# Piece loads at even units, stores a unit later, PSUM banks by first write, four stacking DMAs on ScalarE: attention and gated recurrence on eight cores

## The chip, the cores and the metric

One Trainium2 chip, all 8 cores, one program on each, no traffic between them. The metric is the device time of the slowest core in microseconds, the median over several runs. TensorE (PE), VectorE (DVE), ScalarE (ACT), GpSimd (POOL) and SyncE (SP) each run their own stream of instructions in order; semaphores are all that ties them together.

## The reference

```python
x = x + attention(layernorm(x))          # x: 8 x 1024 x 512, 16 heads of 32, causal, softmax, out projection
x = x + recurrence(layernorm(x))
def recurrence(x):                        # scan over the 8 batch rows; the 1024 tokens are the scan's batch
    for xt in x:
        f = sigmoid(xt @ wf.T + c @ uf.T + bf)
        i = sigmoid(xt @ wi.T + c @ ui.T + bi)
        g = tanh(xt @ wc.T + c @ uc.T + bc)
        c = f * c + i * g
    return tanh(x @ wo.T + c @ uo.T + bo)
```

Inputs and outputs are fp32.

## The kernel before

**Sharing out.** Every core takes every eighth token as its queries (128 queries of each of the 8 batch rows) and computes keys and values for all 1024 tokens of every row. Matrices are split into a high and a low fp16 part, and a product is three passes (high*high, high*low, low*high). All matmuls of projections go through one helper, line 772.

**Groups and units.** A batch row has four groups of four heads: 32 groups, n = 0 to 31, each of 8 units, u = 0 to 7. A unit is one tile of 128 keys. `timeline()` writes one list of steps for all engines, and each engine runs the steps that have code for it, in that order. So a step that waits holds up everything that stands behind it on its engine. In unit u of group n PE computes the scores of tile u, the second factor of tile u-3, parts of the keys of group n+2, parts of the values of the next row, and the maxima of group n+1.

**Keys.** PE fills a PSUM bank (`keys`), ScalarE copies its high part to `kstage` (line 1065), DVE subtracts to get the low part (`keys_low`, line 1447), and SP copies `kstage` by 12 DMAs of 64 KB (line 646, "stacking") into `ks`: for each of four heads the high part twice and the low part once, 32 partitions each. PE waits for all of them (`k_stacked`) at the group's first maximum chunk (line 873), and ScalarE at the copy of the next group's keys.

**Maxima.** Six chunks a group, each a matmul (lines 873, 879) and a DVE pass (lines 1474, 1478). `max_parts` splits the four maxima into two fp16 parts (1488, 1489), PE turns them (`max_rows`, 889), ScalarE copies them to the shift rows (1084), and the next group's scores need that.

**Probabilities.** Scores go to two banks in turn; ScalarE takes two exponentials of each (1098, 1101), GpSimd subtracts for the low part (1288).

**Work banks.** Three PSUM banks serve keys, values_in, queries, turns and projections. `work_uses` numbers the uses in the order in which they finish, `bank_of` is that number modulo 3, and `take` makes PE wait until whoever reads the use three numbers earlier is done.

**Weight pieces.** The eight matrices of the recurrence come as 32 pieces of 256 KB. First DVE reduces each to its maximum (`piece_top`, line 1536, groups 0 to 11, at the units of TOPS_AT), with two slots: at `piece_top(i)` SP asks for piece i+2 (line 583). Then each is loaded again, split by ScalarE and DVE (`piece_high`, `piece_low`) and stored to `ff_dram` (line 669). Near the end `load_ff` brings the matrices back, 1 MB each (line 694).

**Normalisation.** Each batch row's token statistics (DVE, line 1336) go through DRAM and come back as a 1 MB broadcast (`moments_in`, line 631); four chunks of 512 KB are centered by GpSimd (1271), scaled by DVE (1428), split by ScalarE and GpSimd (1281). SP issues all DMAs of the kernel.

**Tail of a row.** `TAIL` puts the output projection and second norm of row b-1 into the units of the second and third group of row b: heads_turn (1, 2), project_out (1, 3), add_own (1, 5), ln2_turn (2, 3), each pair being (group in the row, unit).

Of the kernel before, what the change touches and what calls it, by code (L numbers as in the profile page):

```python
# [17 lines left out]
ALU = mybir.AluOpType  # L18
# [43 lines left out]

TOPS_AT, TOPS_SKIP, SPLITS_AT, SCALE_LATER = (1, 6, 7), ((1, 1), (2, 1)), (0, 6), 4
ROUNDS = ((0, 1), (1, 2), (2, 3), (3, 5))
MADE_SELECT, MADE_FIRST, MADE_SHIFTS, MADE_ONES, MADE_ZEROS, MADE_ALL = 11, 12, (13, 15, 16), 14, 17, 18

MAX_AT = {2: (0, 1), 3: (2,), 4: (3,), 5: (4, 5)}
FIRST_MAX_AT = {2: (0, 1), 3: (2, 3), 4: (4, 5)}
# [7 lines left out]
        "ln2_turn": (2, 3)}  # L76
STACK_QUERIES_AT = ((1, 0), (2, 0))

KEYS_AT = {0: ((0, 0), (0, 1)), 1: ((1, 0),), 2: ((1, 1),)}
# [6 lines left out]

THIRD_STATS_AT, THIRD_LATER, THIRD_CHUNKS_AT = (6, 7, 9, 10), 8, (17, 19, 25, 27)

# [4 lines left out]

ENDING = {(6, 0): (("load_ff", 0),), (4, 0): (("load_ff", 1),), (4, 3): tuple(("load_x2", b) for b in range(B - 2)),
          (3, 4): (("load_ff", 2),), (3, 5): (("output_x", 0),), (2, 0): (("output_x_copy", 0),),
          (2, 2): (("output_x", 1), ("output_x_copy", 1)), (2, 3): (("output_x", 2), ("output_x_copy", 2), ("load_x2", B - 2)),
          (2, 5): (("output_x", 3), ("output_x_copy", 3)), (1, 0): (("output_x", 4), ("output_x_copy", 4)),
          (1, 1): (("output_x", 5), ("output_x_copy", 5)), (1, 2): (("output_x", 6), ("output_x_copy", 6)), (1, 3): (("state_start",),), (1, 4): (("gate_x", 0, 0),),
# [30 lines left out]
def timeline():  # L129
# [3 lines left out]
    def add(*step):  # L133
        steps.append(step)
# [61 lines left out]
    for t in range(TT):  # L196
        if t:
            add("values_low", 0, t - 1)
        second_batch(t - TT)
        for part in range(2):  # L200
            add("values_in", 0, t, part)
        if t == TT - 1:
            add("max_rows", 0)
        if t == 0:
            add("token_stats", 1, 2)
            add("token_stats", 1, 3)
            add("token_moments", 1)
            add("moments_in", 1)
# [12 lines left out]
    tops, splits, lows = list(range(PIECES)), list(range(PIECES)), []  # L221
    for n in range(GROUPS):
        b, g = divmod(n, NG)
        for u in range(UNITS):
# [6 lines left out]
            if u == 6 and n + 1 < GROUPS:  # L231
                add("max_parts", n + 1)
            if n == 0:
                second_batch(u)
            for step in later.get(unit_index(n, u), ()):
                add(*step)


            maxima = [("max_chunk", n + 1, k) for k in MAX_AT.get(u, ())] if n + 1 < GROUPS else []
            if (n, u) == (GROUPS - 3, 3):  # L240

                add("keys_low", GROUPS - 1, 1)
            for step in maxima[:1]:
                add(*step)
# [11 lines left out]
            if u in (1, 3) and n + 2 < GROUPS and (n, u) != (GROUPS - 3, 3):  # L256
                add("keys_low", n + 2, u // 2)
            if u in (5, 7) and b + 1 < B:
                add("values_low", b + 1, 2 * g + u // 6)
# [4 lines left out]
            for stage, at in TAIL.items():  # L264
                if b and (g, u) == at:
                    add(stage, b - 1)
            if u >= LAG:
                add("values", n, u - LAG)
            elif n:
                add("values", n - 1, u - LAG + UNITS)  # L270
                if u == LAG - 1:
                    add("heads_copy", n - 1)
            if u == 7 and n + 1 < GROUPS:
                add("max_rows", n + 1)
            if lows:
                add("piece_low", lows.pop(0))
            if tops and u in TOPS_AT and (n, u) not in TOPS_SKIP:
                add("piece_top", tops.pop(0))
                if not tops:
                    add("piece_reduce")  # L280
                    scale_at = unit_index(n, u) + SCALE_LATER
            elif not tops and unit_index(n, u) == scale_at - SCALE_LATER + 1:
                add("piece_turn")
# [11 lines left out]

    last_tail = [(stage, B - 1) for stage in TAIL]

    def beside(t, count):
# [4 lines left out]
    for t in range(B):  # L303
# [5 lines left out]
        add("gate_c", t, 1)  # L309
        beside(t, 1)  # L310
        add("gate_x", t, 3)
# [4 lines left out]
        if t + 1 < B:  # L316
# [3 lines left out]
            beside(t, 1)  # L320
        beside(t, 1)
        if t == 0:
# [25 lines left out]
USE = work_uses()  # L348
FILLED_BY = list(USE)


def build(nc, a):
    with ExitStack() as ctx:
# [152 lines left out]
        def bank_of(use):  # L506
            return WORK + use % WORK_BANKS

# [45 lines left out]
        def _(sp):  # L554
# [79 lines left out]
            def keys_low(n, half):  # L634
# [28 lines left out]

            def piece_top(i):
                load_piece(i + 2)

            def piece_low(i):
                sp.wait_ge(piece_done, i + 1)
# [9 lines left out]

            def add_own(b):
# [3 lines left out]
            def ln2_turn(b):  # L683
                sp.wait_ge(turned_done, 2 * b + 2)
                sp.dma_start(x2_dram[b], turned[:, :, :, :].rearrange("p l e q -> p (l e q)")).then_inc(x2_stored, 16)

            def load_ff(part):
# [8 lines left out]
                if part == 0:  # L696
                    sp.wait_ge(scaled, chunk_index(B, 0))
                    load("wo", w_out2, w_out_loaded)
                    sp.wait_ge(work_ready, USE["keys", (B - 1) * NG - 1, 1] + 1)
                    sp.wait_ge(work_ready, USE["values_in", B - 2, TT - 1] + 1)  # L700
                    load("wf", w_gates[0], w_gates_loaded[0])
                    load("wi", w_gates[1], w_gates_loaded[1])
                    sp.wait_ge(work_ready, USE["queries", B - 1] + 1)
                    load("uf", u_gates[0], u_gates_loaded[0])
                if part == 1:
                    sp.wait_ge(work_ready, USE["values_in", B - 1, TT - 1] + 1)
                    load("ui", u_gates[1], u_gates_loaded[1])
                if part == 2:
                    sp.wait_ge(work_ready, USE["keys", GROUPS - 1, 1] + 1)
                    load("wc", w_gates[2], w_gates_loaded[2])  # L710
                    load("uc", u_gates[2], u_gates_loaded[2])
                    load("uo", u_out2, u_out_loaded)

# [13 lines left out]
            def output(b):  # L727
# [3 lines left out]
            run({"first_loads": first_loads, "first_low": first_low_, "weight_low": weight_low,  # L731
                 "second_loads": second_loads, "token_stats": token_stats, "token_moments": moments_out,
                 "moments_in": moments_in, "load_chunk": load_chunk, "keys_low": keys_low,
                 "queries_stack": queries_stack, "masks": masks, "piece_top": piece_top, "piece_low": piece_low,
                 "heads_norm": heads_norm, "add_own": add_own,
                 "ln2_turn": ln2_turn, "load_ff": load_ff, "load_x2": load_x2, "output": output})
            sp.wait_ge(out_stored, 16 * B)


        @block.tensor  # L740
        def _(pe):
            def take(use):

                if use < WORK_BANKS:
# [115 lines left out]
            def max_chunk(n, k):  # L860
# [147 lines left out]
        def _(act):  # L1008
# [78 lines left out]
            def scores(n, u):  # L1087
# [82 lines left out]
            def output(b):  # L1170
                act.wait_ge(pre_done, b + 1)
                if b >= 2:
# [4 lines left out]
                 "weight_split": weight_split, "chunk_high": chunk_high, "queries": queries, "keys": keys,  # L1177
                 "values_in": values_in, "max_rows": max_rows, "scores": scores, "heads_copy": heads_copy,
                 "heads_high": heads_high, "ln2_high": ln2_high, "heads_turn": heads_turn, "ln2_turn": ln2_turn,
# [133 lines left out]
        def _(dve):  # L1313
# [366 lines left out]
```

## Time and profile before

| | |
|---|---|
| median of 3 runs | 876.88 us (872.18 to 882.39) |
| profiled execution | 883.24 us |
| slowest core's span in it | 881.5 us (core 2; the others 861.0 to 877.6) |
| PE busy | 748.0 us, 85% |
| DVE, ACT, POOL busy | 534.8, 460.5, 380.2 us |
| mean granted PE clock | 0.949 to 0.964 over the cores |

The span is the time from the first to the last instruction of a core; 1.7 us of the profiled time lie around it. All rows below are of core 2. The first number of a row of the timeline is its start in us, the second its length; the engine "SPq" is SP issuing a DMA, and the length is that of the issue, not of the transfer. In brackets stands how long the engine had been idle, and whose work ended that. The groups begin, by the matmul of `max_rows` ahead of each, at 88.5 (0), 111.0 (1), 135.0 (2), 151.4 (3), 172.1 (4), 194.4 (5), 278.8 (9), 329.6 (11), 351.2 (12), 369.6 (13), 410.9 (15), 636.1 (27) and 661.7 us (28).

### The profile page before, as it was taken

What the parts mean: (1) busy time and instruction counts of PE and PEld (TensorE: products, weight loads), DVE (VectorE), ACT (ScalarE), POOL (GpSimd) and SP (SyncE); (2) the same over time, 40 slices, a digit from 0 to 9 for tenths busy, and PEclk for the clock granted to TensorE, in tenths of its full rate; (3) what the DMA queues carried; (4) which work ended last, traced back from release to release, by engine and by line L of the source; (5) the groups of instructions that cost most, each with busy time, mean ns of one, the idle gap of its engine ahead of it and who ended that gap; (6) DMA issues with size and microseconds to landing.
All of it is one profiled execution on the core that took longest, in us unless ns stands there. A gap on an engine that the chain in (4) does not pass through costs nothing.

```text
span 881.5 us, 21007 instructions; the slowest of 8 cores (861.0 to 881.5 us)
## 1 busy us (share of the span) xinstructions
PE 748.0 (85%) x8242; PEld 472.7 (54%) x8242; DVE 534.8 (61%) x1220; ACT 460.5 (52%) x940; POOL 380.2 (43%) x374
## 2 busy tenths in 40 slices
PE   1586979896899588989999998999969898999992
PEld 1252435453555254645555554555534568999991
DVE  6786947762876286668747866764634524344347
ACT  3323546553666265658757666865736653233223
POOL 5425626742765185457727745762323430000002
PEclk9979889998999699999999999999979999999997
DMA  8626265764468545656674655634554710300002
GB/s 255 199 66 192 59 183 140 180 156 139 106 172 181 125 109 166 162 183 170 211 220 113 195 139 166 192 106 125 188 170 131 238 56 14 122 2 2 2 3 96
DMA packets 74658, 119.71 MB, mean 136 GB/s; under 512 B 26176, under 2 KB 37440, under 8 KB 72512
## 3 DMA queue, kind: packets, MB, share of 16 engines
q1 hardware_dynamic: 74560, 118.37, 47.1%
q8 instruction: 66, 1.08, 0.6%
q14 instruction: 32, 0.26, 0.1%
HBM read 75.28 MB, written 14.74 MB: 102 GB/s over the span
## 4 chain that ended last, share of the span: by engine, by line
PE 47%; DVE 15%; SPq 12%; DMA 11%; issue 7%; POOL 5%; ACT 4%; DVEq 0%; ACTq 0%; POOLq 0%
PE ps L772 37%; SPq L646 9%; DMA piece<-in_w_ff 4%; PE ps L924 3%; PE ps L906 2%; PE ps L879 2%; DMA ks<-kstage 2%; POOL pt L1288 2%; DVE xt L1428 2%; DMA moments<-moments_dram 1%; DVE mparts L1489 1%; DVE kstage L1447 1%; POOL xn L1281 1%; DVE unmaxed L1474 1%; DMA moments_dram<-token_moments 1%
## 5 line engine op out<-in xcount | busy, mean ns | idle before, releaser
L1288 POOL TENSOR_TENSOR pt<-p,pt 128x512 f16<-128x512 f32 (+7 forms) x256 | 202.2, 798 | 285.9 <-ACT p L1101 285.5
L772 PE MATMUL ps<-xn,w_in 128*128 128x512 f16 (+1 forms) x1152 | 223.3, 342 | 2.0 <-DVE xn L1368 1.8
L1098 ACT ACTIVATE pt<-ps,exp_scale 128x512 f16<-128x512 f32 (+7 forms) x256 | 128.3, 501 | 143.9 <-PE ps L908 143.8
L772 PE MATMUL ps<-w_in,xn 128*128 128x512 f16 x768 | 191.4, 389 | 10.9 <-DVE kstage L1447 10.9
L1478 DVE CUSTOM_DVE_ANT_0 unmaxed<-ps,mask_q,mx_from 128x512 bf16<-128x512 f32 x128 | 95.1, 750 | 95.9 <-PE ps L879 94.0
L1101 ACT ACTIVATE p<-ps,exp_scale 128x512 f32<-128x512 f32 (+7 forms) x256 | 129.2, 505 | 14.7 <-POOL pt L1288 14.6
L772 PEld LDWEIGHTS ps<-xn,w_in 128*128 128x128 f16 x1152 | 92.3, 102 | 79.6 <-issue 18.2
L772 PEld LDWEIGHTS ps<-w_in,xn 128*128 128x128 f16 x768 | 73.5, 99 | 90.7 <-DVE kstage L1447 13.5
L924 PEld LDWEIGHTS ps<-v,pt 128*128 128x128 f16 x2048 | 93.2, 98 | 50.8 <-issue 6.3
L924 PE MATMUL ps<-v,pt 128*128 128x65 f16 x2048 | 105.3, 194 | 4.0 <-POOL pt L1288 3.9
L906 PE MATMUL ps<-qs,ks 128*128 128x128 f16 (+7 forms) x1024 | 79.3, 198 | 5.3 <-ACT qs L1084 3.9
L1447 DVE TENSOR_TENSOR kstage<-ps,kstage 128x512 f16<-128x512 f32 x64 | 43.9, 686 | 58.2 <-ACT kstage L1065 58.2
L1158 ACT ACTIVATE xs<-ps,gate_bias,gate_scale 128x128 f32<-128x128 f32 x96 | 36.9, 453 | 80.1 <-PE ps L772 80.1
L879 PE MATMUL ps<-ks,qs 96*128 96x512 f16 x128 | 49.7, 391 | 27.7 <-DVE mx_late L1474 26.3
L772 PE MATMUL ps<-v,xn 128*128 128x128 f16 x1152 | 68.4, 219 | 0.0
L772 PE MATMUL ps<-kstage,w_in 128*128 128x128 f16 x1152 | 68.2, 219 | 0.0
L772 PEld LDWEIGHTS ps<-v,xn 128*128 128x128 f16 x1152 | 65.3, 98 | 0.2
L772 PEld LDWEIGHTS ps<-kstage,w_in 128*128 128x128 f16 x1152 | 65.3, 98 | 0.2
L1271 POOL TENSOR_TENSOR xt<-xt,moments 128x1024 f32<-128x1024 f32 x25 | 59.8, 2392 | 12.1 <-DMA xt<-in_x_t 6.8
L906 PEld LDWEIGHTS ps<-qs,ks 128*128 128x128 f16 x1024 | 53.5, 98 | 20.5 <-ACT qs L1084 13.9
L1303 POOL TENSOR_TENSOR pt<-pt,xt 128x512 f32<-128x512 f32 x4 | 6.0, 1502 | 129.3 <-ACT xt L1174 129.3
L1078 ACT ACTIVATE v<-ps 128x512 f16<-128x512 f32 x64 | 39.1, 611 | 42.1 <-PE ps L772 41.5
(138 smaller groups left out, 973.4 us busy)
## 6 DMA issues: line engine op xcount, KB each, us to landing
ks<-kstage SPq DMA_DIRECT2D x384, 64.0 KB, 2.0
piece<-in_w_ff SPq DMA_DIRECT2D x64, 256.0 KB, 4.9
xt<-in_x_t SPq DMA_DIRECT2D x26, 512.0 KB, 5.2
xs<-in_x_nat SPq DMA_DIRECT2D x24, 512.0 KB, 6.9
ff_dram<-piece_parts SPq DMA_DIRECT2D x32, 256.0 KB, 4.1
moments<-moments_dram SPq DMA_DIRECT2D x7, 1024.0 KB, 7.1
pt<-in_x_nat SPq DMA_DIRECT2D x8, 512.0 KB, 8.9
xn<-ff_dram SPq DMA_DIRECT2D x4, 1024.0 KB, 10.3
```

The source lines that it names most:

```text
L646: sp.dma_start(ks_v[r * D:(r + 1) * D, n % K_SLOTS, h], kstage_v[h * D:(h + 1) * D, l]).then_inc(k_stacked, 16)
L772: last = nc.tensor.matmul(out, lhs(x, e), rhs(y, e), start=start and e == 0 and k == 0, stop=stop and e == EC - 1 and k == len(PASSES) - 1 ...
L879: nc.tensor.matmul(ps[:, MAXB + count % 2, :], qs[0:3 * D, b % 2, g, h, :], ks_v[0:3 * D, n % K_SLOTS, h, 0:HALF], start=True, stop=True). ...
L906: nc.tensor.matmul(bank[:, h, 0:NQ - u * OWN], ks_v[:, n % K_SLOTS, h, u * P:(u + 1) * P], qs[:, b % 2, g, h, u * OWN:NQ], start=h == 0, s ...
L924: last = nc.tensor.matmul(bank[:, h], pt_v[:, u, l, h, :], v_v[:, b % 2, u, g * HG + h, :], start=(u, h, l) == (0, 0, 0), stop=(u, h, l) = ...
L1078: nc.scalar.activation(v_v[:, b % 2, t, :, 0:D], work(use).rearrange("p (h d) -> p h d", h=H), ACT.Copy).then_inc(v_high, 1)
L1098: nc.scalar.activation(pt_v[:, u, 0, :, u * OWN:NQ], bank, ACT.Exp, scale=exp_scale[:, 0:1])
L1101: nc.scalar.activation(p32[:, count % 2, :, 0:columns], bank, ACT.Exp, scale=exp_scale[:, 0:1]).then_inc(exp_done, 1)
L1271: nc.gpsimd.tensor_tensor(chunk_at(b, e), chunk_at(b, e), moments_v[:, 0], ALU.subtract).then_inc(centered, 1)
L1288: nc.gpsimd.tensor_tensor(pt_v[:, u, 1, :, u * OWN:NQ], p32[:, count % 2, :, 0:NQ - u * OWN], pt_v[:, u, 0, :, u * OWN:NQ], ALU.subtract). ...
L1447: nc.vector.tensor_tensor(kstage_v[:, 1, cols], work(USE["keys", n, half]), kstage_v[:, 0, cols], ALU.subtract).then_inc(k_done, 1)
L1478: nc.vector.tensor_tensor_reduce(unmaxed[:, count % 2], ps[:, MAXB + count % 2, :], mask_q[:, 0:HALF], -1.0 / SHIFT_ROW, mx_from[:, h:h + ...
```

## The change

- `TOPS_AT` goes from units 1, 6, 7 to 1, 4, 7. SP asks for the next piece one unit after the reduction; stores of pieces, of x1 and x2 and of the token moments are issued a unit after the step that makes them. `a_unit_later` does this: it appends steps to the list of the next unit, behind that unit's scores.
- The third row's statistics and chunks move (units 9, 10 to 11, 12; chunks two units on). The turn and scale of the pieces' maximum come a unit later. Head 4's maximum chunk moves from unit 5 to unit 4.
- The eight loads of the recurrence's matrices, so far in three steps, are eight steps from group 25 to group 30.
- Banks are dealt in the order in which PE first writes them (`bank_order`).
- From group 2 on SP stacks only the two high copies (8 DMAs), and ScalarE issues the four DMAs of the low part, one unit later.
- `max_parts` first reduces the maxima a second time into PSUM (`kept`) and subtracts from there; PE waits for that subtraction before it writes that bank again.

```diff
-TOPS_AT, TOPS_SKIP, SPLITS_AT, SCALE_LATER = (1, 6, 7), ((1, 1), (2, 1)), (0, 6), 4
+TOPS_AT, TOPS_SKIP, SPLITS_AT, SCALE_LATER = (1, 4, 7), ((1, 1), (2, 1)), (0, 6), 5
-MAX_AT = {2: (0, 1), 3: (2,), 4: (3,), 5: (4, 5)}
+MAX_AT = {2: (0, 1), 3: (2,), 4: (3, 4), 5: (5,)}
+STORES = {"add_own": "x1_store", "ln2_turn": "x2_store"}
-THIRD_STATS_AT, THIRD_LATER, THIRD_CHUNKS_AT = (6, 7, 9, 10), 8, (17, 19, 25, 27)
+THIRD_STATS_AT, THIRD_LATER, THIRD_CHUNKS_AT = (6, 7, 11, 12), 10, (19, 21, 27, 29)
-ENDING = {(6, 0): (("load_ff", 0),), (4, 0): (("load_ff", 1),), ... (3, 4): (("load_ff", 2),), ...
+ENDING = {(7, 0): (("load_ff", 0),), (6, 0): (("load_ff", 1),), (6, 5): (("load_ff", 2),), (5, 2): (("load_ff", 3),),
+          (4, 0): (("load_ff", 4),), ... (3, 4): (("load_ff", 5),), ... (2, 0): (("load_ff", 6), ...
+          (2, 5): (("load_ff", 7), ...
...
+    deferred = {}
+    def a_unit_later(n, u, *step):
+        deferred.setdefault(unit_index(n, u) + 1, []).append(step)
...
+            for step in deferred.pop(unit_index(n, u), ()):
+                add(*step)
...
+                if step[0] == "token_moments":
+                    a_unit_later(n, u, "moments_out", step[1])
...
+                if u == 3:
+                    a_unit_later(n, u, "keys_low_stack", n + 2)
...
+                    if stage in STORES:
+                        a_unit_later(n, u, STORES[stage], b - 1)
...
+                a_unit_later(n, u, "piece_store", lows[0])
                 add("piece_low", lows.pop(0))
...
+                a_unit_later(n, u, "piece_load", tops[0])
                 add("piece_top", tops.pop(0))
...
-FILLED_BY = list(USE)
+def bank_order():
+    return [key for key in dict.fromkeys((stage, *(at[:-1] if stage in ("keys", "values_in") else at))
+                                         for stage, *at in TIMELINE) if key in USE]
+HELD_BY = bank_order()
+TAKEN = {key: index for index, key in enumerate(HELD_BY)}
+TAKEN_BY_USE = [TAKEN[key] for key in USE]
...
-            return WORK + use % WORK_BANKS
+            return WORK + TAKEN_BY_USE[use] % WORK_BANKS
...
                 for h in range(HG):
-                    for r, l in enumerate((0, 0, 1)):
-                        sp.dma_start(ks_v[r * D:(r + 1) * D, n % K_SLOTS, h], kstage_v[h * D:(h + 1) * D, l]
+                    for r in range(2 if n >= 2 else 3):
+                        sp.dma_start(ks_v[r * D:(r + 1) * D, n % K_SLOTS, h], kstage_v[h * D:(h + 1) * D, r // 2]
...
-                stage, *at = FILLED_BY[use - WORK_BANKS]
+                stage, *at = HELD_BY[taken - WORK_BANKS]
...
+                if n and k == 1:
+                    pe.wait_ge(max_split, n)
...
+            def keys_low_stack(n):
+                act.wait_ge(k_done, 2 * n + 2)
+                if n >= K_SLOTS:
+                    act.wait_ge(scores_ready, unit_index(n - K_SLOTS + 1, 0))
+                elif n == K_SLOTS - 1:
+                    act.wait_ge(w_done, 3)
+                for h in range(HG):
+                    nc.scalar.dma_start(ks_v[2 * D:3 * D, n % K_SLOTS, h], kstage_v[h * D:(h + 1) * D, 1]
+                                        ).then_inc(k_stacked, 16)
...
+                kept = ps[:, MAXB + 1, 0:HG]
+                nc.vector.tensor_reduce(kept, mxall[:, :].unsqueeze(2), AX_X, ALU.max)
                 after(nc.vector.tensor_reduce(by_head[:, 0], mxall[:, :].unsqueeze(2), AX_X, ALU.max))
-                nc.vector.tensor_tensor(by_head[:, 1], mxall[:, :], by_head[:, 0], ALU.subtract).then_inc(max_split, 1)
+                nc.vector.tensor_tensor(by_head[:, 1], kept, by_head[:, 0], ALU.subtract).then_inc(max_split, 1)
```

## Rows read from the trace of the kernel before

**Rows 1.** Windows: stretch, its length, busy time of each engine, granted clock, DMA share.

```profile
88.50:351.20 262.70, 219.87 (x2109) 121.23 (x2109) 171.11 (x375) 140.50 (x287) 142.25 (x131) 0.92 0.55 144
351.20:661.70 310.50, 286.32 (x2881) 160.67 (x2881) 201.20 (x449) 202.74 (x418) 164.32 (x167) 0.97 0.58 167
```

**Rows 2.** Windows of groups 1, 3, 5, 9, 11, 12-15, 13, 15, 27 (PE, PEld, DVE, ACT, POOL).

```profile
111.00:135.00 24.00, 17.54 (x165) 9.37 (x161) 11.84 (x35) 10.03 (x21) 7.34 (x9) 0.86 0.64 173
...
151.40:172.10 20.70, 16.19 (x164) 8.75 (x161) 14.85 (x30) 12.31 (x25) 16.37 (x13) 1.00 0.74 191
...
194.40:224.70 30.30, 21.03 (x186) 10.72 (x182) 11.11 (x25) 12.01 (x25) 10.11 (x9) 0.89 0.44 134
...
278.80:312.50 33.70, 22.01 (x186) 10.94 (x182) 11.17 (x25) 12.01 (x25) 10.10 (x9) 0.80 0.50 125
...
329.60:351.20 21.60, 17.78 (x162) 9.46 (x162) 14.66 (x40) 11.28 (x23) 11.79 (x12) 0.92 0.56 172
...
351.20:426.70 75.50, 69.87 (x721) 39.87 (x721) 55.35 (x119) 51.11 (x106) 46.14 (x44) 1.00 0.61 180
...
369.60:392.40 22.80, 19.28 (x186) 10.32 (x183) 11.06 (x24) 13.02 (x27) 10.07 (x9) 1.00 0.68 199
...
410.90:426.70 15.80, 15.79 (x162) 8.79 (x162) 12.99 (x28) 11.27 (x24) 12.21 (x12) 1.00 0.74 229
...
636.10:661.69 25.59, 18.81 (x167) 9.49 (x163) 8.79 (x22) 11.27 (x26) 5.95 (x8) 0.80 0.60 196
```

**Rows 3.** Waits in total (us, times, longest); then timeline of SP, DVE, PE.

```profile
DVE piece_tops L1536 <- DMA piece<-in_w_ff: 24.8, 5, 10.3
...
282.82 1.21 SPq L583 DMA_DIRECT2D piece<-in_w_ff  x2
...
294.31 0.69 DVE L1536 TENSOR_REDUCE piece_tops<-piece 128x1 f32<-128x512 f32 x1 [10.31 <-DMA piece<-in_w_ff]
...
295.66 0.61 PE L879 MATMUL ps<-ks,qs 96*128 96x512 f16 x1 [8.17 <-DVE mx_late L1474]
298.12 2.74 PE L772 MATMUL ps<-w_in,xn 128*128 128x512 f16 x6 [1.85 <-DVE kstage L1447]
...
120.89 1.28 DVE L1336 BATCH_NORM_STATS2 stats<-xs 128x6 f32<-128x512 f32 x2 [8.33 <-DMA xs<-in_x_nat]
```

**Rows 4.** Timeline of SP and PE in group 27.

```profile
630.97 6.63 SPq L669 DMA_DIRECT2D ff_dram<-piece_parts  x1
...
638.83 7.86 SPq L646 DMA_DIRECT2D ks<-kstage  x12
...
648.51 0.64 PE L873 MATMUL ps<-ks,qs 96*64 96x512 f16 x2 [6.65 <-DMA ks<-kstage]
```

**Rows 5.** Timeline of PE in group 13, and its waits in total.

```profile
380.32 1.47 PE L772 MATMUL ps<-w_in,xn 128*128 128x512 f16 x6 [1.81 <-DVE kstage L1447]
...
PE ps L772 <- DVE kstage L1447: 11.7, 7, 1.9
```

**Rows 6.** Two DVE lines (shortest/median/longest ns), timeline of DVE and POOL, PE's waits.

```profile
L1489 DVE TENSOR_TENSOR mparts<-mxall,mparts x32: 165/167/2121, 86.2 to 707.6; 128x4 f16<-128x4 f32 x32
...
L1447 DVE TENSOR_TENSOR kstage<-ps,kstage x64: 657/686/693, 33.4 to 685.2; 128x512 f16<-128x512 f32 x64
...
390.56 1.71 DVE L1489 TENSOR_TENSOR mparts<-mxall,mparts 128x4 f16<-128x4 f32 x1
...
389.90 2.35 POOL L1271 TENSOR_TENSOR xt<-xt,moments 128x1024 f32<-128x1024 f32 x1
...
PE ps L889 <- DVE mparts L1489: 21.5, 14, 7.4
```

**Rows 7.** Timeline of SP in group 7; window of group 15 behind unit 4's exponentials.

```profile
251.83 0.33 SPq L583 DMA_DIRECT2D piece<-in_w_ff  x1
254.90 7.58 SPq L646 DMA_DIRECT2D ks<-kstage  x12
...
421.80:427.30 5.50, 5.50 (x68) 3.25 (x67) 3.57 (x11) 2.98 (x8) 4.08 (x5) 1.00 0.60 182
```

More of the change, by code:

```diff
@@ L92 @@
              2: (("chunk_high", 3),), 3: (("remainder", 3), ("fill_ones", None))}
[L94 to L97, printed above, removed]
+ENDING = {(7, 0): (("load_ff", 0),), (6, 0): (("load_ff", 1),), (6, 5): (("load_ff", 2),), (5, 2): (("load_ff", 3),),
+          (4, 0): (("load_ff", 4),), (4, 3): tuple(("load_x2", b) for b in range(B - 2)),
+          (3, 4): (("load_ff", 5),), (3, 5): (("output_x", 0),), (2, 0): (("load_ff", 6), ("output_x_copy", 0),),
+          (2, 2): (("output_x", 1), ("output_x_copy", 1)), (2, 3): (("output_x", 2), ("output_x_copy", 2)), (2, 4): (("load_x2", B - 2),),
+          (2, 5): (("load_ff", 7), ("output_x", 3), ("output_x_copy", 3)), (1, 0): (("output_x", 4), ("output_x_copy", 4)),
           (1, 1): (("output_x", 5), ("output_x_copy", 5)), (1, 2): (("output_x", 6), ("output_x_copy", 6)), (1, 3): (("state_start",),), (1, 4): (("gate_x", 0, 0),),
@@ L207, in timeline @@
             add("token_moments", 1)
+            add("moments_out", 1)
             add("moments_in", 1)
@@ L242, in timeline @@
                 add("keys_low", GROUPS - 1, 1)
+                a_unit_later(n, u, "keys_low_stack", GROUPS - 1)
             for step in maxima[:1]:
@@ L281, in timeline @@
                     scale_at = unit_index(n, u) + SCALE_LATER
-            elif not tops and unit_index(n, u) == scale_at - SCALE_LATER + 1:
+            elif not tops and unit_index(n, u) == scale_at - SCALE_LATER + 2:
                 add("piece_turn")
@@ L296, in timeline @@
     last_tail = [(stage, B - 1) for stage in TAIL]
+    for stage, store in STORES.items():
+        last_tail.insert(last_tail.index((stage, B - 1)) + 1, (store, B - 1))
     def beside(t, count):
@@ L309, in timeline @@
         add("gate_c", t, 1)
-        beside(t, 1)
+        beside(t, 2)
         add("gate_x", t, 3)
@@ L320, in timeline @@
             beside(t, 1)
-        beside(t, 1)
+        beside(t, 2)
         if t == 0:
@@ L662, in masks, with load_next_piece, piece_store @@
                 load_piece(1)
-            def piece_top(i):
+            def load_next_piece(i):
                 load_piece(i + 2)
-            def piece_low(i):
+            def piece_store(i):
                 sp.wait_ge(piece_done, i + 1)
@@ L677, in heads_norm, with x1_store, x2_store @@
                 sp.dma_start(x_own[:, :], a["x_own"][b]).then_inc(own_loaded, 16)
-            def add_own(b):
+            def x1_store(b):
                 sp.wait_ge(x1_done, b + 1)
                 sp.dma_start(x1_dram[b], x1[:, :]).then_inc(x1_stored, 16)
-            def ln2_turn(b):
+            def x2_store(b):
                 sp.wait_ge(turned_done, 2 * b + 2)
@@ L698, in load_ff @@
                     load("wo", w_out2, w_out_loaded)
+                if part == 1:
                     sp.wait_ge(work_ready, USE["keys", (B - 1) * NG - 1, 1] + 1)
@@ L701, in load_ff @@
                     load("wf", w_gates[0], w_gates_loaded[0])
+                if part == 2:
                     load("wi", w_gates[1], w_gates_loaded[1])
+                if part == 3:
                     sp.wait_ge(work_ready, USE["queries", B - 1] + 1)
                     load("uf", u_gates[0], u_gates_loaded[0])
-                if part == 1:
+                if part == 4:
                     sp.wait_ge(work_ready, USE["values_in", B - 1, TT - 1] + 1)
                     load("ui", u_gates[1], u_gates_loaded[1])
-                if part == 2:
+                if part == 5:
                     sp.wait_ge(work_ready, USE["keys", GROUPS - 1, 1] + 1)
                     load("wc", w_gates[2], w_gates_loaded[2])
+                if part == 6:
                     load("uc", u_gates[2], u_gates_loaded[2])
+                if part == 7:
                     load("uo", u_out2, u_out_loaded)
@@ L731, in _ @@
             run({"first_loads": first_loads, "first_low": first_low_, "weight_low": weight_low,
-                 "second_loads": second_loads, "token_stats": token_stats, "token_moments": moments_out,
+                 "second_loads": second_loads, "token_stats": token_stats, "moments_out": moments_out,
                  "moments_in": moments_in, "load_chunk": load_chunk, "keys_low": keys_low,
-                 "queries_stack": queries_stack, "masks": masks, "piece_top": piece_top, "piece_low": piece_low,
-                 "heads_norm": heads_norm, "add_own": add_own,
-                 "ln2_turn": ln2_turn, "load_ff": load_ff, "load_x2": load_x2, "output": output})
+                 "queries_stack": queries_stack, "masks": masks, "piece_load": load_next_piece, "piece_store": piece_store,
+                 "heads_norm": heads_norm, "x1_store": x1_store,
+                 "x2_store": x2_store, "load_ff": load_ff, "load_x2": load_x2, "output": output})
             sp.wait_ge(out_stored, 16 * B)
@@ L742, in take @@
             def take(use):
-                if use < WORK_BANKS:
+                taken = TAKEN_BY_USE[use]
+                if taken < WORK_BANKS:
                     return
-                stage, *at = FILLED_BY[use - WORK_BANKS]
+                stage, *at = HELD_BY[taken - WORK_BANKS]
                 if stage == "weight_turn":
@@ L1177, in _ @@
                  "weight_split": weight_split, "chunk_high": chunk_high, "queries": queries, "keys": keys,
-                 "values_in": values_in, "max_rows": max_rows, "scores": scores, "heads_copy": heads_copy,
+                 "values_in": values_in, "max_rows": max_rows, "scores": scores, "keys_low_stack": keys_low_stack, "heads_copy": heads_copy,
                  "heads_high": heads_high, "ln2_high": ln2_high, "heads_turn": heads_turn, "ln2_turn": ln2_turn,
```

## The prediction

> **What bounds the kernel now.** I read the windows by stage first, then by head group. Between 88.5 us and 661.7 us lie 28 of the 32 head groups, and TensorE (PE) is busy for 506 of those 573 us [rows 1]. So the order of questions is: what does a batch of four groups cost when nothing is late, and where is it dearer? The batch of groups 12 to 15 takes 75.5 us at full clock, with ScalarE (ACT) busy 51 us and VectorE (DVE) 55 us; its second group takes 22.8 us and its fourth 15.8 us [rows 2]. I call these the floor; PE sets it. Against it, group 5 takes 30.3, group 9 33.7, group 11 21.6, group 3 20.7, group 1 24.0 and group 27 25.6 us [rows 2]. These dear groups are the first half of the answer. The second half is small waits inside the floor itself. Behind the last head groups runs the recurrence, PE work that the change does not touch but for the place of two stores.
>
> **Late weight pieces (term A).** The wait rows name them: DVE stood still for a piece five times, 24.8 us in all. In group 9 the queue issues two pieces at 282.8, DVE waits 10.3 us for one and resumes at 294.3, and PE, which needs the row maxima that stand behind it in DVE's order, stands 8.2 us and then 1.85 us more for the keys' low part [rows 3]. The clock of that group is 0.80, and of group 5 0.89, against 1.00 in the floor batch [rows 2], so part of the price is matmuls at the 1.2 GHz level after the stall. Pieces are reduced at units 1, 6, 7; piece i+2 is asked for at the reduction of piece i, so the piece asked for at unit 6 is needed at unit 1, three units on, and the one of unit 7 at unit 6. At 1, 4, 7 with the load a unit later, each has four or five units. What counts more is the place in SP's queue. The load of unit 6 stood behind the keys' stacking (12 issues) and the 1 MB load of the moments; the one that replaces it is issued at unit 5, ahead of the moments. The next one, issued at unit 0, is still behind them but is needed at unit 4, where the maxima of the old group 9 stood already at 294: the landing took some 11.5 us from the issue [rows 3] and four units of a second group are 22.8/8*4 = 11.4 us, so it may be just on time. Excess over the floor: 7.5 + 10.9 + 5.8 (group 11, where the reduction of the last pieces is awaited, and the turn of their maximum is now a unit later) = 24.2 us. I take 20 and leave 4 for pieces that are still late.
>
> **The third batch's start (B).** In group 1 DVE waits 8.3 us for token rows [rows 3], in unit 9; the statistics of that pair move to unit 11, two units (4.7 us by 75.5 us for 32 units [rows 2]) later. I take 4.5. Group 3 is 4.9 us over the floor, with GpSimd busy 16.4 of its 20.7 us [rows 2]; the chunks move two units on, which takes one pass of GpSimd out of that group. I take 2. Sum 6.5.
>
> **The loads of the last weights (C).** Four matrices of 1 MB are asked for at once. The next issue on SP, a store of 256 KB, then takes 6.6 us, the keys' stacking follows and ends at 646.7, and PE stands 6.65 us [rows 4]. The group is 9.8 us over the fourth group's floor. The change spreads them over five groups, one at a time; each is asked for ahead of its need by groups. One 1 MB load beside a stacking can still delay it by some us, so 8.5 of 9.8.
>
> **Banks by first write (D).** The third unit of a batch's second group starts values_in before project_out, but both get banks in the order in which they finish, so values_in gets the bank of the keys' second half, whose low part DVE makes only in that unit. PE waits 1.81 us for it in group 13, and such a wait stands in the second group of seven batches, the last of them short: 11.7 us in all [rows 5]. Dealt by first write, values_in gets the bank of the first half, long free, and project_out, behind six matmuls of values_in (1.47 us in the row, some 1.3 start to start), gets the late one. It still waits about 0.5. Six waits by 1.3 = 7.8; I take 7. The other stages I followed through a batch's twenty uses: none gets a bank released later than a unit before.
>
> **The maxima's remainder through PSUM (E).** The subtraction of four columns takes 0.165 us at least and 2.12 at most. The one at 390.56 takes 1.71 and ends at 392.27, when GpSimd's 2.35 us pass that began at 389.90 ends. Both its operands lie in SBUF; the 64 subtractions with a PSUM operand never took over 0.693 at 0.686 median, with GpSimd as busy beside them [rows 6]. With one operand in PSUM it should take 0.17. PE waits 21.5 us for it, 7.4 of them once at the start, so 14.1 in 13 waits [rows 6]. Five of these are of 1.72 us, each behind a subtraction of 1.71 that is 1.54 too long (7.7); two are of 1.42 and 0.93, all of it such excess (2.35); of the rest 1.5 us are, and the remainder stays, since there the subtraction was short. That is 11.5 us; the extra reduction (taken as the shortest subtraction, 0.165) gives back 11 * 0.165 = 1.8. I take 9. The wait added on PE is for the maxima of the group before, done some units earlier: nothing. Putting head 4's maximum a unit earlier moves DVE work into unit 4, which has only ScalarE's lighter load beside it: nothing either way.
>
> **ScalarE's four issues (F), the unknown.** No row shows ScalarE issuing a DMA. SP's rows bound it: an isolated issue takes 0.33 us, twelve stacking issues take 7.58 us, 0.63 each [rows 7]. Four are 1.3 to 2.5 us of ScalarE's stream per group. They stand behind unit 4's exponentials. In a floor group ScalarE is busy 2.98 of the 5.5 us from there to the next group's copy of the shift rows, so 2.5 us are free [rows 7]; behind the issues stand the copy of the values and the exponentials of units 5 to 7, and PE and GpSimd wait for those. 2.5 into 2.5 just fits. Its wait for the keys' low part costs nothing where DVE is a unit ahead. If issues of SP and ScalarE take turns, four cost 4 * 1.26 = 5.0. I take the end nearest the rows, 0.63, and 0.3 us a group for what pokes out: 30 * 0.3 = 9 us lost. SP's share of the stacking falls from 7.6 to 5.0 us in return, which also brings stores and loads behind it forward; I count no gain beyond A and C. The Trainium skill weighs against me here: "Perfetto Trace Analysis", section "DMA Instruction — HWDGE (DVE, Sync)", says that the block that generates descriptors is shared by the issuing sequencers and locked by one at a time. No row here shows two of them issuing. By that rule the price is the turn-taking one, and the result is the second rival's.
>
> The stores that are issued a unit later no longer hold SP's queue in front of the stacking; each reader of them (a batch, or two pieces, later) has more than a unit of slack. The splitting of pieces starts and ends a step later, at group 27, and the last matrix is asked for in group 30: free.
>
> **The sum.** Against the profiled execution's own 883.2 us: 20 + 6.5 + 8.5 + 7 + 9 = 51 us gained, 9 lost, 42 net: **841 us**. The median of the three runs is 876.9, 6.3 below the profiled time. Stalls, which differ from core to core, make most of that difference, and the floor under them is the same, so I take 841 for the runs as well, 4% under their median. What a measurement of this kernel can tell from no change is about 1%.
>
> **Rivals.**
> 1. The pieces still land late. Not a byte less is moved, and the DMA engines are at 0.5 to 0.8 of their time; a load queued behind 1 MB lands after 11 us whoever asks for it. Then A and B give nothing: 883.2 - 24.5 + 9 = 868. Against it: the dear piece was queued behind the moments only because of its unit. Chance 0.14.
> 2. ScalarE becomes the bound (the slower side). If its issues alternate with SP's, which issues its eight in the same 5 us, the burst is 5.0 us where 2.5 are free; 2.5 stick out in each of 30 groups, 75 us. With all gains: 883.2 - 51 + 75 = 907. It decides from 0.63 us an issue upward; at 0.9 it costs 33 us and gives 865. For it: both queues issue at unit 4 without fail. Against it: the isolated issue needs 0.33 only, so half of the 0.63 may be waiting for one's own predecessor. Chance 0.11 for slower than before, 0.05 for the mild form.
> 3. Everything goes in full and ScalarE's issues are free: 24.2 + 6.5 + 9.8 + 7.8 + 11.5 = 60, so 823. Chance 0.08 for this or less.
> 4. The stacking as a whole is not sooner: the keys' low part starts a unit later, lands beside the rest, and the maxima and the next keys' copy wait for it as before. It says what it does only for SP. It takes some 10 us off the gains, 851, and lies within my own range.
>
> **How the numbers follow.** The forecast, 841 with its own range of 823 to 858, has 0.62 (rival 4 in it); 0.08 lies below 823, 0.14 at rival 1, 0.05 at 865, 0.11 above 885. The range that holds 8 in 10 goes from 815 to 878: it takes in rival 1 and the mild form of rival 2. Faster by over 1% (under 868): 0.62 + 0.08 + half of rival 1 + 0.03 = 0.80, within 1% 0.09, slower by over 1% 0.11.
>
> **What would show it.** A: groups 5 and 9 at 23 to 25 us, DVE's waits for pieces under 6 us in all. C: no issue on SP over 2 us in front of a stacking, group 27 under 19 us. D: the waits of PE for the keys' low part under 5 us. E: every subtraction at about 0.17 us. F: ScalarE's issues at 0.3 to 0.65 us each, and the undisturbed batch at 73 us or less. I am wrong if that batch is over 76 us (F), or if waits for pieces stay (A).

## The result and the profile after

| | before | changed |
|---|---|---|
| median | 878.79 us (4 runs, 872.18 to 882.39) | 839.96 us (4 runs, 837.23 to 841.78) |
| ratio | | 0.955, interval 0.951 to 0.959 |
| profiled execution, span of its slowest core | 883.2, 881.5 us | 837.2, 835.4 us |
| spread of the cores' spans | 861.0 to 881.5 us | 825.1 to 835.4 us |

On a second chip, beside the last experiments, the same kernel took 835.83 us (834.75 to 837.75), ratio 0.950 (0.945 to 0.955). Below, "the changed kernel" stands for these two ratios, 0.950 and 0.955. The forecast was 841. Medians and ratios leave out the few executions in which one die ran at a lower clock than the other and the time was some per cent longer (one each in e4, e6, e7 and e8).

The windows of the changed kernel (core 3; columns as in [rows 1]): groups 0 to 11, 12 to 27, 28 to 30, and from group 31's shift rows to the end; then the batch of groups 12 to 15, then groups 1, 5, 9, 11 and 27 alone.

```profile
86.70:309.60 222.90, 209.61 (x2110) 117.91 (x2110) 170.04 (x385) 139.99 (x289) 146.86 (x132) 0.98 0.63 169
309.60:607.80 298.20, 283.53 (x2883) 159.08 (x2881) 203.96 (x466) 202.50 (x418) 168.79 (x167) 0.99 0.61 173
607.80:663.00 55.20, 46.16 (x466) 25.35 (x464) 26.81 (x76) 31.10 (x69) 18.11 (x25) 0.91 0.52 157
663.00:835.40 172.40, 151.81 (x2521) 142.10 (x2521) 73.40 (x216) 55.83 (x133) 13.23 (x16) 0.96 0.10 35
309.60:382.70 73.10, 70.07 (x723) 39.59 (x721) 54.75 (x124) 50.83 (x106) 47.70 (x44) 1.00 0.62 182
...
111.90:129.50 17.60, 15.90 (x163) 8.86 (x161) 10.96 (x34) 10.01 (x21) 7.37 (x9) 1.00 0.65 194
...
181.80:201.50 19.70, 19.18 (x183) 10.26 (x182) 10.54 (x26) 11.52 (x24) 8.58 (x9) 1.00 0.74 202
254.60:274.30 19.70, 19.18 (x185) 10.24 (x182) 10.55 (x26) 11.51 (x24) 8.51 (x9) 1.00 0.75 197
291.80:309.60 17.80, 15.99 (x165) 8.94 (x163) 14.68 (x38) 10.70 (x25) 11.36 (x11) 1.00 0.75 191
...
591.70:607.80 16.10, 15.96 (x165) 8.70 (x162) 8.86 (x23) 11.00 (x26) 5.96 (x8) 1.00 0.97 280
```

Against [rows 1, 2]: the first twelve groups fell from 262.7 to 222.9 us, the next sixteen from 310.5 to 298.2, of which group 27 alone is 25.6 to 16.1. Group 9 fell from 33.7 to 19.7 and group 5 from 30.3 to 19.7, below the old floor of 22.8, and their clock is 1.00 where it was 0.80 and 0.89. The floor batch is 73.1 us for 75.5. The last groups, 28 to 30, are dearer: 55.2 us against 710.5 - 661.7 = 48.8 before. With 1.8 less in front and 1.4 more behind that makes the 46.1 us between the spans: -1.8 - 39.8 - 12.3 + 6.4 + 1.4. These are slowest cores; in the mean over the eight cores of each profiled execution the first twelve groups fell from 251.8 to 222.5 us, the next sixteen from 310.8 to 297.5, and groups 28 to 30 rose from 48.7 to 52.5.

The waits of the changed kernel (us in all, times, longest), for [rows 3, 5, 6]: DVE's for pieces, PE's for the keys' low part, PE's for the maxima's remainder, ScalarE held up by its own issues; then its line of the remainder's subtraction.

```profile
DVE piece_tops L1589 <- DMA piece<-in_w_ff: 2.2, 2, 1.4
...
PE ps L809 <- DVE kstage L1498: 3.6, 7, 0.6
...
PE ps L929 <- DVE mparts L1542: 2.8, 2, 2.5
...
ACT v L1118 <- issue: 39.2, 21, 3.2
...
L1542 DVE TENSOR_TENSOR mparts<-ps,mparts x32: 164/164/166, 86.4 to 660.1; 128x4 f16<-128x4 f32 x32
```

The pieces are in time (2.2 us of waits; 6.2 at most on any core), the bank's wait is down from 1.8 to 0.5 us each, as put, and every subtraction takes 0.164 to 0.166 us, where it took up to 2.12. In the timeline of SP and ScalarE, first the queue around batch 1's moments (compare [rows 3]), then both queues in group 18:

```profile
175.58 5.79 SPq L677 DMA_DIRECT2D ks<-kstage  x8
181.41 0.56 SPq L604 DMA_DIRECT2D xt<-in_x_t  x1
182.02 0.45 SPq L614 DMA_DIRECT2D piece<-in_w_ff  x1
182.57 0.37 SPq L662 DMA_DIRECT2D moments<-moments_dram  x1
...
433.65 4.97 SPq L677 DMA_DIRECT2D ks<-kstage  x8
...
433.72 0.51 ACTq L1152 DMA_DIRECT2D ks<-kstage  x1
434.26 0.74 ACTq L1152 DMA_DIRECT2D ks<-kstage  x1
435.03 1.26 ACTq L1152 DMA_DIRECT2D ks<-kstage  x2
```

The first piece now goes out ahead of the moments' 1 MB. And SP issues its eight in 4.97 us, 0.62 each, the pace of [rows 7], while ScalarE issues its four in 2.6 us beside it: the two do not take turns. All stacking issues of ScalarE and of SP in the changed kernel, then SP's in the kernel before (shortest/median/longest ns):

```profile
L1152 ACTq DMA_DIRECT2D ks<-kstage x120: 514/598/1869, 103.5 to 639.3; - x120
L677 SPq DMA_DIRECT2D ks<-kstage x264: 507/576/1932, 44.0 to 636.7; - x132
...
L646 SPq DMA_DIRECT2D ks<-kstage x384: 507/591/1887, 42.9 to 692.9; - x192
```

Over the eight cores of the changed kernel, an issue of SP that runs beside one of ScalarE takes 0.646 us in the mean (704 of them), and one that runs alone takes 0.640 (1044).

### The profile page after: what moved, and what is told of

Read it like the earlier page. It is cut to its first block, busy times and chain, and to the rows that moved or that the text cites. A ratio compares the mean times of both kernels' runs of the same rounds, so it can differ in the third digit from the quotient of the medians.

```text
span 835.4 us, 21101 instructions; the slowest of 8 cores (825.1 to 835.4 us)
## 1 busy us (share of the span) xinstructions
PE 741.9 (89%) x8242; PEld 470.0 (56%) x8242; DVE 535.8 (64%) x1252; ACT 460.0 (55%) x940; POOL 387.9 (46%) x374
## 3 DMA queue, kind: packets, MB, share of 16 engines
q1 hardware_dynamic: 68800, 110.50, 46.1%
## 4 chain that ended last, share of the span: by engine, by line
PE 57%; DMA 9%; DVE 9%; POOL 9%; issue 6%; SPq 5%; ACT 3%; ACTq 1%; DVEq 0%; POOLq 0%
PE ps L809 44%; PE ps L964 4%; POOL xt L1322 4%; DMA xt<-in_x_t 4%; PE ps L946 3%; POOL pt L1339 3%; SPq L686 2%; PE ps L919 2%; PE ps L913 2%; DMA moments<-moments_dram 2%; DMA moments_dram<-token_moments 2%; SPq L677 1%; POOL xn L1332 1%; DMA ks<-kstage 1%; DMA v<-in_w_att 1%
## 5 line engine op out<-in xcount | busy, mean ns | idle before, releaser
L809 PE MATMUL ps<-xn,w_in 128*128 128x512 f16 (+1 forms) x1152 | 218.8, 337 | 2.0 <-DVE xn L1419 1.8
L946 PEld LDWEIGHTS ps<-qs,ks 128*128 128x128 f16 x1024 | 52.5, 98 | 27.9 <-ACT qs L1124 20.0
```

The costliest lines, as they stand in the source:

```text
L809: last = nc.tensor.matmul(out, lhs(x, e), rhs(y, e), start=start and e == 0 and k == 0, stop=stop and e == EC - 1 and k == len(PASSES) - 1 ...
L946: nc.tensor.matmul(bank[:, h, 0:NQ - u * OWN], ks_v[:, n % K_SLOTS, h, u * P:(u + 1) * P], qs[:, b % 2, g, h, u * OWN:NQ], start=h == 0, s ...
```

## The experiments

Ratios are to the kernel before on the same chip, with the 95% interval. They come from four chips, and the changed kernel itself ran on two of them, so e1 to e8 are compared with it by these ratios. "In the mean" is the mean over the eight cores of a profiled execution.

**The pieces: units alone, from both sides.**

```diff
 # e1_units_back, on the changed kernel
-TOPS_AT, ... = (1, 4, 7), ((1, 1), (2, 1)), (0, 6), 5
+TOPS_AT, ... = (1, 6, 7), ((1, 1), (2, 1)), (0, 6), 5
 # e5_units_alone, on the kernel before
-TOPS_AT, ... = (1, 6, 7), ((1, 1), (2, 1)), (0, 6), 4
+TOPS_AT, ... = (1, 4, 7), ((1, 1), (2, 1)), (0, 6), 4
```

> The changed kernel with TOPS_AT back at units 1, 6, 7; loads still a unit later. If the place of the reductions is what took the waits for pieces away, about 18 us come back (ratio to before 0.975), groups 5 and 9 go over 27 us, and DVE waits over 20 us for pieces. If the shorter queue on SP and the later statistics did it, the ratio stays near 0.955 and DVE waits under 6 us.

> The kernel before with TOPS_AT at units 1, 4, 7 and nothing else. If the spacing alone is enough to take most of term A, 12 to 20 us faster than before (ratio 0.977 to 0.986), DVE's waits for pieces under 10 us. If the spacing only works with the shorter queue and the later issue, ratio over 0.99 and waits over 15 us.

Measured: e1 841.52 us, 0.954 (0.947 to 0.961), DVE waits 13.0 us for pieces, and group 5 is 25.2 us in place of 19.7 on the slowest core (22.1 for 19.9 in the mean); neither of its two cases in full, since the waits come back in part and the time does not. e5 867.13 us, 0.988 (0.981 to 0.994), waits 10.6 us where they were 24.8: just short of its first case on both counts. So the spacing is worth some 11 us in the old kernel and nothing that shows in the time of the new one.

**Stacking back to SP, and the queue as a whole.**

```diff
 # e2_sp_stacks_all, on the changed kernel; e8_queue_back has this too
-                    for r in range(2 if n >= 2 else 3):
+                    for r in range(3):
 # ... and keys_low_stack issues nothing
 # e8_queue_back, also:
-TOPS_AT, ... = (1, 4, 7)
+TOPS_AT, ... = (1, 6, 7)
-                a_unit_later(n, u, "piece_load", tops[0])
-                add("piece_top", tops.pop(0))
+                add("piece_top", tops[0])
+                add("piece_load", tops.pop(0))
```

> The changed kernel with all 12 stacking DMAs on SP, none on ScalarE. If ScalarE's issues cost what the forecast took (0.3 us a group), this is 9 us faster on ScalarE's side and gives part of it back where SP's longer burst delays the keys' copy: between 835 and 842. If the stacking on two queues is a gain of its own, this is slower than 843 (ratio over 0.96), with ScalarE's copy of the keys waiting over 15 us for the stacking.

> The changed kernel with three things undone at once: units 1, 6, 7, a piece asked for in the step of the reduction, all 12 stacking DMAs on SP. Each of the first and third by itself cost nothing beyond the interval. If they are substitutes for each other, the waits for pieces return here: DVE waits over 18 us, and the time is 12 to 20 us over the changed kernel, ratio 0.968 to 0.978. If the pieces were no part of the gain, ratio under 0.96.

Measured: e2 840.94 us, 0.954 (0.948 to 0.959), ScalarE's copy of the keys waits 10.7 us for the stacking in place of 1.1, and DVE 9.3 us for pieces. In the mean, e2's first twelve groups take 229.1 us where the changed kernel has 222.5 (222.6 on the second chip), and its groups 12 to 30 take 343.7 where that has 350.0 (347.1): the move to ScalarE wins 6.6 us early and loses 3 to 6 later. e8 856.74 us, 0.974 (0.965 to 0.983). The waits of e8, and PE in its group 5:

```profile
DVE piece_tops L1586 <- DMA piece<-in_w_ff: 18.9, 7, 8.0
...
PE ps L919 <- DVE mx_late L1522: 22.6, 10, 5.4
...
200.64 0.61 PE L919 MATMUL ps<-ks,qs 96*128 96x512 f16 x1 [3.81 <-DVE mx_late L1522]
```

The chain of [rows 3] is back: late piece, late maxima, PE idle. Undone together, the three cost about 0.019 to 0.024 of 877 us, 17 to 21 us, with a wide interval: in the profiled executions it is 849.9 against 837.2, and the first twelve groups are 15.7 us longer in the mean. The units or the stacking by themselves cost nothing in time, since each stands in for the other. Both times the later issue was still there, and how much that alone brings was not tried.

**Banks by finish again.**

```diff
 HELD_BY = bank_order()
+HELD_BY = list(USE)
 TAKEN = {key: index for index, key in enumerate(HELD_BY)}
```

> The changed kernel with banks dealt by finish again. By the forecast PE's waits for the keys' low part return (1.8 us in seven groups), 7 to 9 us slower, ratio 0.963 to 0.966. The rival is that they are absorbed by other slack, ratio 0.955 to 0.958.

Measured: 845.66 us, 0.960 (0.952 to 0.968). PE's waits for the keys' low part:

```profile
PE ps L810 <- DVE kstage L1499: 11.4, 7, 1.8
```

The second groups are 21.0 to 22.6 us in place of 19.7; in the mean the six of groups 5 to 25 are 8.6 us longer together. That is the mechanism as put. Its time, 4 to 9 us by the two ratios of the changed kernel, agrees with 7, but it lies between the two cases of the expectation, and the intervals overlap.

**The maxima's remainder from SBUF again.**

```diff
-                nc.vector.tensor_reduce(kept, mxall[:, :].unsqueeze(2), AX_X, ALU.max)
...
-                nc.vector.tensor_tensor(by_head[:, 1], kept, by_head[:, 0], ALU.subtract).then_inc(max_split, 1)
+                nc.vector.tensor_tensor(by_head[:, 1], mxall[:, :], by_head[:, 0], ALU.subtract).then_inc(max_split, 1)
```

> The changed kernel with the remainder of the maxima taken from SBUF again. By the forecast the subtraction takes up to 2.1 us again and the time is 7 to 9 us more, ratio 0.963 to 0.966. The rival: with DVE earlier in its order through the other parts, PE no longer waits for it, ratio under 0.958.

Measured: 838.49 us, 0.952 (0.946 to 0.959): no difference. Its subtraction, and PE's waits for it and for the late maxima:

```profile
L1541 DVE TENSOR_TENSOR mparts<-mxall,mparts x32: 165/432/2343, 87.5 to 659.7; 128x4 f16<-128x4 f32 x32
...
PE ps L929 <- DVE mparts L1541: 14.8, 7, 9.0
PE ps L919 <- DVE mx_late L1525: 10.1, 4, 3.7
```

and in the changed kernel:

```profile
PE ps L919 <- DVE mx_late L1525: 14.6, 7, 3.8
```

The long subtractions are back, but PE waits only 5.8 us for them beyond the 9.0 at the start, in six waits, where it waited 14.1 before the change. And it waits less for the late maxima: 9.7 us in the mean with the old form, 14.1 with the new (13.7 on the second chip). Nor is the wait at the start a gain: with the old form group 0 begins at 87.8 us in the mean in place of 85.5 (86.2), and is then 23.4 us long in place of 25.5 (25.4).

**The last weights' loads together.**

```diff
-ENDING = {(7, 0): (("load_ff", 0),), (6, 0): (("load_ff", 1),), (6, 5): (("load_ff", 2),), (5, 2): (("load_ff", 3),),
+ENDING = {(6, 0): tuple(("load_ff", part) for part in range(4)),
...
-          (3, 4): (("load_ff", 5),), ... (2, 0): (("load_ff", 6), ... (2, 5): (("load_ff", 7), ...
+          (3, 4): tuple(("load_ff", part) for part in range(5, 8)), ...
```

> The changed kernel with the loads of the last matrices together again: four at group 26, one at group 28, three at group 29. By term C, 8 us slower, ratio 0.963 to 0.966, with an issue of 5 us or more on SP and PE waiting over 5 us for the stacking in group 27. The rival: SP's shorter burst leaves room, ratio under 0.958.

Measured: 848.62 us, 0.965 (0.957 to 0.974). SP and PE in its groups 26 and 27:

```profile
594.05 9.09 SPq L700 DMA_DIRECT2D ff_dram<-piece_parts  x1
603.23 0.74 SPq L614 DMA_DIRECT2D piece<-in_w_ff  x1
604.06 5.00 SPq L677 DMA_DIRECT2D ks<-kstage  x8
...
613.65 0.64 PE L913 MATMUL ps<-ks,qs 96*64 96x512 f16 x2 [7.63 <-DMA ks<-kstage]
```

The stuck store, the stacking behind it and PE's stall are those of [rows 4]. Some 9 to 13 us, of which group 27 has 8.7 in the mean (24.8 for 16.1).

**The third batch's start back.**

```diff
-THIRD_STATS_AT, THIRD_LATER, THIRD_CHUNKS_AT = (6, 7, 11, 12), 10, (19, 21, 27, 29)
+THIRD_STATS_AT, THIRD_LATER, THIRD_CHUNKS_AT = (6, 7, 9, 10), 8, (17, 19, 25, 27)
```

> The changed kernel with the third batch's statistics and chunks at their old units. By term B, 6 us slower (ratio 0.960 to 0.964), all of it in groups 1 to 4. The rival: group 1 was dear because of the order of SP's queue, which is changed in other ways, ratio under 0.957.

Measured: 843.01 us, 0.959 (0.953 to 0.965). DVE's wait for the token rows is back by half:

```profile
DVE stats L1387 <- DMA xs<-in_x_nat: 4.0, 1, 4.0
```

It is 3.2 to 4.8 us on every core, yet PE hardly feels it: group 1 takes 18.1 us in the mean against 17.9 and 17.6 in the changed kernel's two executions. Groups 0 to 3 take 77.4 us against 76.3 in both. By the ratios the whole is between 3 and 8 us, not clear of the noise, and these groups hold 1.1 of it. The other side of this test is e8: with the new units and SP's queue as it was, DVE waits 0.7 us at most for the token rows, and group 1 takes 17.6 us on seven of eight cores. In e5, which has neither, the wait is 6.6 to 9.5 us and the group takes 22.0 to 24.6.

**Eight issues on ScalarE.**

```diff
-                    for r in range(2 if n >= 2 else 3):
+                    for r in range(1 if n >= 2 else 3):
...
+                    for r in (1, 2):
+                        nc.scalar.dma_start(ks_v[r * D:(r + 1) * D, n % K_SLOTS, h], kstage_v[h * D:(h + 1) * D, r // 2]
```

> The changed kernel with 8 of the 12 stacking DMAs on ScalarE and 4 on SP. ScalarE's burst becomes 8 by 0.63 = 5.0 us where 2.5 are free. If the free time computed from the trace is right, up to 2.5 us stick out in each of 30 groups: 30 to 75 us slower, ratio over 0.99. If the exponentials' two banks and the lag of three units hide more than that, ratio under 0.975.

Measured: 904.39 us, 1.028 (1.021 to 1.034), 68.6 us over the changed kernel on the same chip: 2.3 us in each of 30 groups. Its waits of PE and ScalarE, two of PE's, then ScalarE in one of its third groups:

```profile
PE ps L946 <- ACT p L1141: 45.8, 29, 4.2
...
ACT v L1118 <- issue: 63.4, 13, 6.2
...
306.01 0.27 PE L946 MATMUL ps<-qs,ks 128*128 128x16 f16 x4 [2.40 <-ACT p L1141]
325.11 0.26 PE L946 MATMUL ps<-qs,ks 128*128 128x16 f16 x4 [1.73 <-ACT p L1141]
...
469.78 3.91 ACTq L1153 DMA_DIRECT2D ks<-kstage  x6
473.73 0.61 ACT L1118 ACTIVATE v<-ps 128x512 f16<-128x512 f32 x1 [4.10 <-issue]
```

PE stops at the scores with 16 columns, unit 7's, which need the exponentials of unit 5: the first thing queued behind the burst that PE needs. Here ScalarE is the bound.

**A better version.**

```diff
 # e10_late_wc: the loads of wc and uc behind the stacking of the last keys
-          (3, 4): (("load_ff", 5),), ... (2, 0): (("load_ff", 6), ("output_x_copy", 0),),
+          (3, 6): (("load_ff", 5),), ... (2, 0): (("output_x_copy", 0),), (2, 1): (("load_ff", 6),),
 # e11_splits_late: as e10_late_wc, and
-TOPS_AT, TOPS_SKIP, SPLITS_AT, SCALE_LATER = (1, 4, 7), ((1, 1), (2, 1)), (0, 6), 5
+TOPS_AT, TOPS_SKIP, SPLITS_AT, SCALE_LATER = (1, 4, 7), ((1, 1), (2, 1)), (3, 6), 5
```

> The changed kernel with two of the 1 MB loads moved: wc from unit 4 of group 29 to unit 6, uc from unit 0 of group 30 to unit 1, both behind the stacking of the last keys. If the load ahead of ScalarE's issues is what makes group 30 late (21.7 us on the slowest core, 3.1 us of PE's wait for the stacking), 2 to 5 us faster than the changed kernel, ratio 0.949 to 0.953. The rival: no change, the late landing comes from the total of the traffic.

> As e10_late_wc, and the pieces split at units 3 and 6 instead of 0 and 6, so that DVE's piece_low of unit 1 moves to unit 4. If the third groups' waits for the maxima (1.1 to 3.8 us each) come from that subtraction queued ahead of them, 4 to 8 us faster than e10_late_wc, ratio 0.941 to 0.947. The rival: ScalarE, which issues its four DMAs at unit 4 with the split now just before them, becomes late there and takes it back, ratio 0.950 or more.

> The changed kernel again, on the same chip as the other three, ratio 0.951 to 0.959 as measured.

Measured: e10 836.00 us, 0.949 (0.942 to 0.955), e12 835.83 us, 0.950. In time the loads moved nothing, but the reason given for them holds. Group 30 takes 16.1 to 21.9 us over the cores of the changed kernel's first profile (mean 18.8), 16.0 to 20.5 in e12 (17.3) and 16.0 to 16.5 in e10. In e8, where ScalarE issues nothing, it takes 16.0 on seven of eight cores. The 1 to 3 us are not seen in the time, since the slowest core of e12 had only 16.3 there. e11 827.00 us (826.51 to 829.29), 0.940 (0.936 to 0.945), 9 us less than e10 where I said 4 to 8: its range lies wholly under that of e12 (834.75 to 837.75). What it moves away from is this, DVE, GpSimd and PE of the changed kernel in group 22:

```profile
506.80 2.60 DVE L1618 SCALAR_TENSOR_TENSOR piece_parts<-piece,ff_scale,piece_parts 128x512 f16<-128x512 f32 x1
...
506.28 2.57 POOL L1332 TENSOR_TENSOR xn<-xt,xn 128x1024 f16<-128x1024 f32 x1
...
510.07 0.61 PE L919 MATMUL ps<-ks,qs 96*128 96x512 f16 x1 [3.79 <-DVE mx_late L1525]
```

DVE's subtraction, 0.75 us by itself, ends 0.55 us behind GpSimd's pass, and the maxima behind it hold PE for 3.8 us. In e11 the subtraction is longer in all (35.5 us for 30.2), since it still meets GpSimd, but in unit 4, where nothing waits for what is behind it: the third groups are 16.9 us where they were 18.4 to 22.5 in e12, the second groups 20.7 for 19.7, and PE's waits for the late maxima 9.1 us for 14.1. The edit moves ScalarE's half of the split too; the two were not tried apart.

## Why the prediction was right, and where it was not

The time, 841, was right within 1 us of the first measurement and 5 of the second. The terms were not all so, and that the sum fits is luck in part.

- **A, 20 us: the size about right, the cause too narrow.** The stalls of groups 5, 9 and 11 are gone, as put. I gave the credit to the place of the reductions and the queue ahead of the second piece. With the places back nothing is lost in time; with places, time of issue and stacking back, 17 to 21 us are by the ratios and 15.7 in the first twelve groups. Rival 1, that the pieces still land late whoever asks, is refuted by the waits of 2.2 us.
- **B, 6.5 us: the cause right for group 1 but not the only one, and the 2 us of group 3 hardly there.** The later statistics end the wait for token rows against the old queue (e8), and the shorter queue ends what PE feels of it with the old units (e7), so neither can be credited alone. Group 1 fell from 24.0 to 17.6 us, more than my 4.5. Group 3 takes 17.5 us in e7 in the mean, 17.0 and 17.5 in the changed kernel: moving the chunks brings half a microsecond at most.
- **C, 8.5 us: right.** 9 to 13 by the ratios of e6, 8.7 in its group 27.
- **D, 7 us: right** in its waits to the tenth, and in time within the noise.
- **E, 9 us: the step that failed is that what PE waits for the remainder is gained when the subtraction is short.** Every instance fell to 0.165 us, yet with the old form the time is the same. I took PE's waits of before as a sum to be had. In the new order PE waits for the old form 5.8 us beyond the start, not 14.1, and where it does not wait for the remainder it waits longer for the late maxima, 14.1 us for 9.7. Why those come later with the new form stays open; the scaling that waits for GpSimd is not the place, as it waits 7.0 us in the mean with the old form and 8.6 with the new.
- **F, 9 us lost: the bound was right; the loss is smaller and comes back elsewhere.** An issue takes 0.6 us (median 0.598), ScalarE has about 2.5 us free, four fit, eight stick out by 2.3 us where I computed 2.5. Four on ScalarE against none makes no difference in time: 3 to 6 us lost from group 12 on, 6.6 won before it, which I had counted as nothing beyond A and C. Rival 2's premise of turn-taking is refuted; its consequence, when the burst is 5 us long, is what e9 shows.
- **The signs.** Groups 5 and 9 went to 19.7 us, below the 23 to 25 I named. The floor batch at 73.1 us is a hair over my 73. With the banks dealt as before (e3) the second groups of the later batches still take 21.3 us in the mean where they took 22.7, and no run says which part brings that 1.4; the earlier maximum chunk and the later stores were never undone.
- **Not foreseen:** group 22 went from 18.5 to 22.1 us in the mean, group 28 from 12.8 to 14.3 and group 30 from 16.0 to 18.8. In e2, without issues on ScalarE, they take 19.0, 13.0 and 16.4, and DVE's subtraction of the pieces never takes over 1.65 us on any core, against 2.60 in the changed kernel. This is the late part of F's price.

By the rule of the Trainium skill ("Perfetto Trace Analysis", "DMA Instruction — HWDGE (DVE, Sync)") that one descriptor block is locked by one sequencer at a time, SP's eight issues beside ScalarE's four would take longer than alone. The trace disagrees for this shape: 0.62 us each in group 18 beside ScalarE's, 0.63 alone in [rows 7], and 0.646 against 0.640 over the whole run.

So the sum was right because errors cancelled: the 9 us of E did not come, and the 9 us of F were not lost on balance.

## What to carry to other kernels

Cost a stall from what stands ahead of the late transfer in the queue that issues it, and expect several cures of one stall to be worth one cure together: undo them in pairs before crediting any. Making one awaited instruction short gains nothing where the reader is then held up by something else in the same order (e4); moving a long instruction to where nobody waits behind it did gain here (e11). Read a claim about one group on all cores before calling it chance or cause: group 30 is slow on some cores and not on others. Work given to an engine fits as long as the burst is shorter than the free time up to the first thing that another engine needs; computed from one window, what sticks out was right within 10%.

## What the runs showed of the hardware

- DMA issues on ScalarE's queue take 0.514 us at least, 0.598 in the median and 1.87 at most for 64 KB between 32 partitions, and hold up ScalarE's next instruction. SP's issues beside them take 0.646 us in the mean, without them 0.640.
- The issue of a 256 KB store right behind four 1 MB loads took 9.09 us in e6 (6.63 before), and all that SP had still to send waited for it.
- A DVE subtraction with two SBUF operands that meets a long GpSimd operation ends just behind it: 0.02 us behind for four columns (in e4 all 156 of 256 that took over 0.3 us; up to 2.34 us for 0.165), 0.55 us behind for 512 columns (all 48 of 256 that took over 0.9 us in the changed kernel; up to 2.60 for 0.75). With one operand in PSUM all 32 took 0.164 to 0.166.
